# One vector's sums and its weight loads at the head of an attention chunk, four row loads one stage earlier

**Profile.** How to read it: one execution, slowest core, us unless ns; L and a number is a source line. 1 busy time by engine, 2 the same in 40 slices (tenths; PEclk the granted TensorE clock), 3 DMA queues, 4 the chain that set the end, 5 groups by cost and what they waited for, 6 DMA issues and landing times.

```text
span 794.4 us, 14563 instructions; the slowest of 8 cores (784.2 to 794.4 us)
## 1 busy us (share of the span) xinstructions
PE 600.9 (76%) x4007; PEld 281.4 (35%) x4067; DVE 386.0 (49%) x590; ACT 320.9 (40%) x424; POOL 345.3 (43%) x404
## 2 busy tenths in 40 slices
PE   0428676788887778866975888659997999999891
PEld 0425322232232223222443444325443444545440
DVE  4455395765346677771686642213332333333331
ACT  0252444655776477763322322213332333333230
POOL 3000555192001234442014780206777766667654
PEclk9967687895899698895999799969999999999996
DMA  9999689999903989999579999957999988888877
GB/s 210 241 327 305 97 182 223 203 195 261 185 1 58 213 192 232 227 257 208 189 221 174 212 219 226 209 153 131 144 156 145 146 130 127 131 132 133 118 107 92
DMA packets 72617, 141.25 MB, mean 178 GB/s; under 512 B 9408, under 2 KB 36512, under 8 KB 72544
## 3 DMA queue, kind: packets, MB, share of 16 engines
q0 software_dynamic: 47040, 62.43, 56.0%
q1 hardware_dynamic: 24192, 77.61, 30.8%
q10 hardware_dynamic: 1312, 0.28, 0.2%
HBM read 130.57 MB, written 41.42 MB: 216 GB/s over the span
## 4 chain that ended last, share of the span: by engine, by line
DMA 32%; PE 29%; issue 15%; DVE 11%; ACT 6%; POOL 3%; SPq 2%; ACTq 1%; DVEq 0%; POOLq 0%
DMA y<-yb,idx_s 19%; DMA wm<-wmod 5%; PE sp L942 4%; PE ps L963 4%; PE ps L899 4%; PE sp L1044 4%; DMA xg<-h_rows,idx_g 3%; PE sp L1047 2%; ACT pT L1619 2%; DMA xg<-h_rows 2%; PE ps L1044 2%; DVE acc L1187 2%; POOL y L770 2%; SPq L548 1%; DMA h_rows<-h_rows 1%
## 5 line engine op out<-in xcount | busy, mean ns | idle before, releaser
L1619 ACT ACTIVATE pT<-sp 128x1024 bf16<-128x1024 f32 (+3 forms) x160 | 139.6, 895 | 85.3 <-PE sp L946 40.9
L770 POOL DMA_INDIRECT y<-yb,idx_s x78 | 123.2, 1579 | 66.9 <-DMA y<-yb,idx_s 41.7
L1047 PE MATMUL sp<-w,xT 128*128 x611 | 148.9, 383 | 2.6 <-ACT xT L1646 1.5
L1475 DVE SCALAR_TENSOR_TENSOR yb<-ps,w_slot,gbv 128x512 f32<-128x512 f32 x78 | 58.6, 751 | 91.2 <-DMA y<-yb,idx_s 61.0
L1646 ACT COPY xT<-ps 128x1024 bf16<-128x1024 bf16 x55 | 55.7, 1013 | 115.4 <-PE ps L1037 104.1
L1457 DVE TENSOR_TENSOR act_s<-sp,silu_s 128x512 bf16<-128x512 f32 x55 | 38.0, 691 | 122.5 <-PE sp L1047 77.8
L1660 ACT ACTIVATE silu_s<-sp 128x512 bf16<-128x512 f32 x55 | 32.8, 597 | 147.7 <-PE sp L1047 95.7
L1047 PEld LDWEIGHTS sp<-w,xT 128*128 128x128 bf16 x624 | 59.7, 98 | 68.7 <-issue 15.4
L942 PE MATMUL sp<-q_aug,k_aug 64*128 64x512 bf16 (+3 forms) x320 | 66.2, 408 | 11.8 <-ACT pT L1619 10.5
L1047 PE MATMUL ps<-w,actT 128*128 x300 | 71.3, 379 | 3.3 <-DVE yb L1475 1.6
L963 PE MATMUL ps<-pT,va 128*32 128x512 bf16 (+3 forms) x320 | 66.3, 412 | 0.0
(11 more groups left out here) (207 smaller groups left out, 870.9 us busy)
## 6 DMA issues: line engine op xcount, KB each, us to landing
wm<-wmod SPq DMA_DIRECT2D x48, 512.0 KB, 10.8
xr<-x SPq DMA_DIRECT2D x16, 512.0 KB, 19.5
w<-w_up POOLq DMA_DIRECT2D x64, 128.0 KB, 9.7
w<-w_down POOLq DMA_DIRECT2D x64, 128.0 KB
xw<-x SPq DMA_DIRECT2D x16, 512.0 KB, 9.9
y<-xw SPq DMA_DIRECT2D x16, 512.0 KB, 8.6
w<-w_gate POOLq DMA_DIRECT2D x64, 128.0 KB
yb<-y SPq DMA_DIRECT2D x10, 512.0 KB, 7.1
```

The lines of the kernel that those rows point to most:

```text
L770: gpsimd.indirect_dma_start(dy_half[:, :], bass.IndirectOffsetOnAxis(ap=idx_s[:, dch, r:r + 1], axis=0), yb[:, t % 2, cols], None, compute ...
L1047: m = pe.matmul(dst, lhsT, w_k[k][:].rearrange("p a b -> p (a b)")[:, bass.ds(place, 512)], start=start, stop=stop)
L1475: vec.scalar_tensor_tensor(yb[:, t % 2, cols], ps[6 + dch][:, :], w_slot[:, r:r + 1], gbv[:, cols], ALU.mult, ALU.mult).then_inc(v_y, 1)
L1619: act.activation(pT[:, u % 4, :, 0:w], sp[u % 2][:, :, 0:w], ACT.Exp).then_inc(a_exp, 1)
```

**Old kernel.**

| what | us |
|---|---|
| median of 3 runs | 796.04 (794.86 to 806.14) |
| the profiled execution | 796.0 |
| its span, slowest core (core 4) | 794.4 |
| the spans of all cores | 784.2 to 794.4 |
| PE busy | 600.9 (76%) |
| DVE busy | 386.0 (49%) |
| ACT busy | 320.9 (40%) |
| GpSimd (POOL) busy | 345.3 (43%) |

**Reference program.**

```python
mod = (_silu(c) @ wmod).reshape(8, 6, 1, -1)
sa, ca, ga, sb, cb, gb = (mod[:, k] for k in range(6))
ga = (2 * (ga >= 0) - 1) * jnp.maximum(jnp.abs(ga), 0.25)   # gb the same
h = _layernorm(x) * (1 + ca) + sa
x = x + ga * attention(h, wq, wk_down, wv_down, wk_up, wv_up, wo)
h = _layernorm(x) * (1 + cb) + sb
xf = h.reshape(N, D)                                        # N = 2048 on a core, D = 1024
shared = silu(xf @ W_shared_gate) * (xf @ W_shared_up) @ W_shared_down
top_scores, top_idx = top_k(softmax(xf @ W_g), 2)
routed = sum over the two experts of score * (silu(xf @ W_gate[e]) * (xf @ W_up[e])) @ W_down[e]
x = x + gb * (shared + routed)
```

**Patch.** The eight sums and two row matmuls of the sixth vector are no longer woven between chunk 3's transposes and projections. With 24 weight loads they stand between the first 12 of chunk 2's 48 units, and the 32 loads of pages 0 to 7 of LOW, until now spread over chunk 3, follow them there. The transposes and projections come in the 36 units that are left. The loads of x's tiles 14 and 15 and of y's tiles 0 and 1, until now in the stage of the shared expert, come at the end of chunk 3's list.

```diff
 def post(i):
-    ahead = [("ldx", i + 2)] if i + 2 < NT else []
+    ahead = [("ldx", i + 2)] if i + 2 < 14 else []
...
-    f = weave(prep_turn(3) + prep_project(3), sums[5] + rows[5])
-    f = with_weights(f, loads((12, 13, 14, 15), LOW) + loads((20, 21), LOW))
+    head = with_weights(sums[5] + rows[5], loads((12, 13, 14, 15), LOW) + loads((20, 21), LOW)) + loads(range(8), LOW)
+    f = prep_turn(3) + prep_project(3)
     f += [("ldx", 0), ("ldx", 1)] + with_weights(post_run(range(0, 3)), loads((22, 23), LOW) + loads((6, 14), UPP))
-    s += merge(attention(2), f)
-
-    f = with_weights(post_run(range(3, 12)), loads(range(8), LOW) + loads((0,), UPP))
+    s += merge_early(attention(2), head, 12, f)
+
+    f = loads((0,), UPP) + post_run(range(3, 12)) + [("ldx", 14), ("ldx", 15), ("ly", 0), ("ly", 1)]
...
-    s += [("lh", 0), ("lh", 1), ("lh", 2), ("ly", 0), ("ly", 1), ("ly", 2)]
+    s += [("lh", 0), ("lh", 1), ("lh", 2), ("ly", 2)]
```

**Effect.** New time over old: 1.0275, so slower.

The changed kernel took 814.54 us in the median against 795.45 us for the kernel before: a ratio of 1.0275 (1.0206 to 1.0344). Measured a second time, beside another set of runs of the kernel before, it was 817.09 against 802.72 us, 1.0158 (1.0100 to 1.0216). The ratios differ mostly by the kernel before, which was faster the first time (795.45 for 802.72 us, the changed kernel 814.54 for 817.09). The ratios leave out runs that fell in a slower state of the chip, so they are not the quotients of these medians. The forecast was 795 us, within 782 to 808.

The account below looks back on a forecast made before the run. Attention was taken as bound by the pair of PE and ACT with single waits between engines, not by transfers. Terms of +5 +1.5 -3 -3 -1.5 gave about -1 us: 795 us, range 782 to 808.

Parts of the forecast that it names:

- PE's stall for the sums: Chunk 2: PE reaches the row matmuls near 202 us, but they can't start before 207; about 5 us lost.
- packing: Chunk 2: chunk 3's transposes and projections go into 16 units instead of 28; another 1 to 2 us lost, entered as +1.5.
- DVE's copies come through sooner: Sums no longer stand between DVE's copies, and its divisions and casts come through sooner; 3 us gained.
- entry into the shared stage: After chunk 3, PE stands 6.40 us for the first tile's rows; with emptier queues 3 us are taken off.
- four loads moved: Loads of x 14, 15 and y 0, 1 leave 360 to 420 us, where DMA is not the limit; 1 to 2 us gained.
- That the last chunk isn't limited by transfers: Chunk 3: DMA is full, but waits name ACT, PE and DVE; full queues cost little there. No size of its own.
- The slow case: Last vector's transfers land later than 207 us, PE's stall grows to 12 us and its clock stays low; ends at 808 us.

**Why the prediction was wrong.**

A unit below is one step of attention, 160 in all, counted by the start of its exponential (medians of eight cores); the third chunk is units 48 to 95, and the head its first 12 units. The forecast was 795 us, from terms of +5 (PE's stall for the sums), +1.5 (packing), -3 (DVE's copies come through sooner), -3 (entry into the shared stage) and -1.5 (four loads moved). The kernel took 814.54 us, ratio 1.0275, and 1.0158 in a second measurement.

- **Main cause: the sums on DVE and the transposes and projections on PE had been each other's filler, and the change parted them.** The kernel before with only this new order in the third chunk, the 32 weight loads and the loads of x and y left where they were, took 812.49 us, ratio 1.0142 (1.0094 to 1.0190), and was 13.9 us late by unit 80 of 160; the changed kernel is 14.2 late there. With the old order put back and the 32 loads kept early, unit 80 is 0.6 us late. So the order is shown as the cause. That it works by filling is read from two things: the sums early alone and the packing alone cost 4.0 and 4.4 us at unit 80 against that run, both together 13.6; and on one core DVE was busy 15.44 us in the head for 7.81 before and 9.14 us in the 20 units behind it for 14.95, PE the other way, 13.50 for 16.75 and then 33.52 for 23.98. From the chunk's first unit to unit 80 PE's idle time grew by 7.8 us and its busy time by 6.3, at a granted clock of 0.84 for 0.93.
- **The step that failed is the packing, the four transposes and the projections put into 16 units instead of 28, sized at 1 to 2 us.** The 20 units behind the head took 42.2 us for 30.2: +12.0. I took the four transposes and the first projections for work that fits anywhere between units. In the kernel before they ran inside the first 12 units, which took 19.9 us with them; with the packing alone, those 12 units take 13.8 us without them, so 6.1 us could be had in front, and the 20 units behind take 41.5 us for 30.2, 11.3 more. In sum that run, its sums spread as before, was 4.4 us late at unit 80 against the run with the old order. The forecast also added the packing to the stall as if the two were independent; the 5.2 us by which both together exceed the two parts are in no term.
- **The stall of PE for the sums was the right mechanism.** Forecast 5 us, from 202 to 207 us, measured 7.55 us, from 197.9 to 205.5 us: PE came sooner than thought. Alone it explains little: with the row matmuls moved behind the head the stall went and the kernel gained some 3 us at unit 80 (12.0 late for 15.3), ratio 1.0131 for 1.0158, whose intervals overlap. The row matmuls then take 3.78 us behind the head, and the transposes there wait 0.78 and 1.79 us for DVE's work on the rows.
- **The credit of 3 us for DVE's copies and casts coming through sooner did not come.** With the sums early and the projections at their old places, PE waited 4.91 us for a copy of DVE's that stood behind the sums, where the kernel before has a wait of 3.31; unit 60 was 4.9 us late, and units 60 to 80 took 29.9 us for 30.2. Sums that are spread come between the copies for 1.28 to 2.67 us at a time; in a row they hold DVE for 11 us but for one division of 0.68.
- **The credit of 3 us for the entry into the shared stage did not come.** The wait there is 6.50 us, 6.40 before, though DMA's share at 330 to 360 us fell from 1.02 to 0.66; from the last unit to the first SiLU it is 13.9 us, 14.1 before. I had put the wait down to full queues without a row that says so.
- **The four loads of x and y gave nothing.** From the first to the 15th SiLU of the shared stage it is 119.1 us, 118.7 before.
- **That the last chunk isn't limited by transfers was right,** and is why moving 32 loads out of it brought nothing: its units 96 to 159 took 90.5 us, 89.2 before, and 88.9 with the new order and the loads left in them.
- The slow case that was named, 808 us with a stall of 12 us, rested on late transfers of the last vector. None was late: the sums ran from 194.1 to 205.2 us with no wait for one.

Open is what the moved loads cost by themselves. With the old order in the third chunk they left a ratio of 1.0056 (1.0025 to 1.0087) and 4.7 us at unit 159, 4.1 of it behind unit 80, where the work that follows attention also stands at other units than before since the loads no longer stand between its items. Those two were not run apart. In the changed kernel, whose list for the last chunk is the same, units 80 to 159 took 115.8 us for 116.0 before, so that loss does not come with that list in every case. Nor was the routed stage's start followed up, where another 3.4 us are lost: it is 17.6 us late, the 15th SiLU of the shared stage 14.2.

**What to carry to other kernels.**

An item in a shared order of work isn't only a cost at its place: ask what the other engines do meanwhile, and move the two together or not at all. A stretch where DMA is idle is no gain to be had while nothing on the chain waits for a transfer. When two engines take turns, count each one's busy and idle time between the same two points of the work before and after; that showed in one row what no list of waits did.

**What the runs showed of the hardware.**

The low clock made part of the loss, which the sum of the forecast had left out: from unit 48 to unit 80 PE was busy 47.02 us for 40.73, at 0.84 for 0.93 of the clock, 1.64 us of it for output matmuls that start sooner. Its clock read 0.50 behind the gap of 7.55 us and 0.69 at 250 to 259 us, with gaps of 1.99 us ahead of this stretch and 2.45 us in it. The wait of 2.95 us for the first projection is no part of the difference: the kernel before waits 3.31 us there, and in both the unit's matmuls behind it took 0.61 us. A pair of f32 row matmuls that came behind the stall took 2.05 us; at the end of the projections, where the kernel before has them and PE had been running at 1.00, a pair took 1.12 us:

```profile
238.47 1.12 PE L853 MATMUL ps<-acc,ones 128*128 128x512 f32 x2
242.75 1.10 PE L853 MATMUL ps<-acc,ones 128*128 128x512 f32 x2 [1.11 <-DVE gbv L1219]
```

These are rows of PE's timeline of the kernel before, the sixth vector's. Nor had I expected how little full queues cost engines that don't wait for them: with the new order and the 32 loads left in the last chunk, DMA stood at 0.01 and 0.07 and units 60 to 80 took 41.7 us; with the loads among these units, at a DMA share of 1.14 and 152 GB/s in 210 to 240 us, they took 42.2 us.
